# Relative attention and two experts: corner blocks as the loaded side of their products, turned maxima in the following step

## The chip, the cores and the metric

The kernel runs on 1 core of one Trainium2 chip. The metric is device time in microseconds, as the median of several executions.

## What is computed

The input is `x` with 2 batches of 2048 tokens of 256 features. A layer of attention with relative positions is followed by a mixture of 8 experts of which 2 are used, each with a residual and a layer norm. What the change touches is the attention:

```python
pos = jnp.arange(S)
idx = jnp.clip(pos[None, :] - pos[:, None], -MAX_REL, MAX_REL) + MAX_REL   # MAX_REL = 20
attn1 = jnp.einsum('bhqd,bhkd->bhqk', q, k)
attn2 = jnp.einsum('bhqd,qkd->bhqk', q, rel_k[idx])
attn = jax.nn.softmax((attn1 + attn2) / scale, axis=-1)
w1 = jnp.einsum('bhqk,bhkd->bhqd', attn, v)
w2 = jnp.einsum('bhqk,qkd->bhqd', attn, rel_v[idx])
```

There are 16 heads of 16 features. Further than 20 positions from the diagonal the relative term is one of two constants, so it is folded into two kinds of keys. Only a band around the diagonal needs its own values.

## The kernel before

Four heads make a group, and there are eight groups. A group is worked in four chunks of 512 queries (`QC`), called the first to the fourth chunk here (numbers 0 to 3), and a chunk in 16 steps, one for each tile of 128 keys in a written order (`ORDER`). Of each step:

- `second` (L821) makes the transposed scores of the tile for two heads at a time (L837), "a score pair" below, twice per step. On the diagonal it first puts in the band's own values, `near`, by a transposition (L835). Where the tile is the neighbour of the diagonal it adds a corner block of 32 x 32 of the band by a product of `pick` and `cparts` (L844). ACT takes the exponential of each pair into `pr` (L954).
- `values` (L849, L863) multiplies the exponentials of the step before with the values.
- Jobs (`run_job`, L760) fill up the step. They prepare the chunks to come. A job "m" makes plain scores in one of three banks (L817), from which DVE takes row maxima (L1089, and L1094 with the band added in a window). A job "d" makes rows of the band. A job "r" turns the maxima of a chunk (L780), "the turned maxima". Jobs "w" and "t" finish a group's outputs.

The jobs are laid out by `plan` (L567) from counts per step, and `places_of` (L869) says after how many jobs of its step the two score pairs and the values come. The counts differ with the chunk: `PLAN_B` for the first, `PLAN_C1` for the second, `PLAN_C2` for the third and `PLAN_A` for the fourth. A DVE job waits for PE, and a PE job for DVE to have emptied its bank, so PE is at most three jobs ahead.

After the last "m" job of a chunk (the closing job) DVE splits the maxima into three bf16 parts (`split_rows`, L1128): a reduction (L1132), a cast (L1133), a subtraction (L1134), a cast (L1135) and a subtraction (L1136). The job "r" needs all of them. DVE copies its result (L1098), and SP sends it into a row of `qs` (L636), which the first score pair of the chunk waits for.

The corner blocks come in by SP (`side`, L660 and L662), six loads a chunk. DVE waits for them ahead of the first job with a window (`NEXT`), turns each block of 32 x 32 (`turn_corners`, L1065) into `corner`, and POOL splits that into three bf16 parts on 3 x 32 partitions (`split_corners`, L992, four instructions: L998, L1001, L1005, L1009). POOL does so in the chunk before, at step 11, behind its copies of the band of that step and of those before (`band`, L1023). In the fourth chunk the last such copies belong to step 9.

Of the kernel before, what the change touches and what calls it, by code (L numbers as in the profile page):

```python
# [438 lines left out]
def attention(nc, t):  # L439
# [7 lines left out]
    with ExitStack() as ctx:  # L447
# [4 lines left out]
        vs = sb("vs", [P, 2, QT * HG * VW + 2 * (HP - VW)], F32)  # L452
        near = sb("near", [P, 2, HG * TPC, WIN], F32)
        side = sb("side", [HP * PARTS, 2, HG * TPC, HP], F32)
        corner = sb("corner", [HP * PARTS, 2, HG * TPC, HP], F32)
        cparts = sb("cparts", [HP * PARTS, 2, 2, HG * TPC, HP], BF16)
        pick = sb("pick", [HP * PARTS, 2, P], BF16)
        band_rows = sb("band_rows", [P, 2, 3, RW], F32)
        pr = sb("pr", [P, PRB, HG, CH], F32)
        pw = sb("pw", [P, HG, S], F32)  # L460
# [20 lines left out]
             "rows_copied", "max_taken_off", "load_held",  # L481
             "rel_turned", "rel_added")]
        s_near = [sem(f"near_loaded{i}") for i in range(2)]
        s_side, s_corner, s_split, s_pick = sem("side_loaded"), sem("corner_turned"), sem("corner_split"), sem("pick_ready")
        SIDES = 16 * 2 * PARTS
        s_wrote = [sem(f"rows_written{i}") for i in range(2)]
        block = ctx.enter_context(nc.Block())
# [79 lines left out]
        def plan(counts, *runs):  # L567

            jobs = [(o, at + i, job) for o, at, js in runs for i, job in enumerate(js)]
            steps = []
            for i in range(QT):
                k = counts[min(i, len(counts) - 1)]
                if 1 < len(jobs) <= k and jobs[-1][2][0] == "r":
                    k = len(jobs) - 1
                steps.append([jobs.pop(0) for _ in range(min(k, len(jobs)))])
            assert not jobs, jobs
            return steps

        PLAN_B = plan([4, 4, 5, 5, 6], (0, AT_B + K1, JB[K1:]), (0, AT_C, JC[:EARLY]))
        PLAN_B0 = plan([6], (0, AT_B + len(JWT), JB0), (0, AT_C, JC[:EARLY]))
        PLAN_C1 = plan([4, 5, 5], (0, AT_C + EARLY, JC[EARLY:LATE]))
        PLAN_C2 = plan([5], (0, AT_C + LATE, JC[LATE:]), (1, AT_A, JA[:AHEAD]))
        PLAN_C2_END = plan([5], (0, AT_C + LATE, JC[LATE:]))
        PLAN_A = plan([4] * 8 + [5], (1, AT_A + AHEAD, JA[AHEAD:]), (1, AT_B, JB[:K1]))
        NONE = [[] for _ in range(QT)]

        V_CUT = (TPC, NT)
# [17 lines left out]
        def _(sp):  # L607
# [34 lines left out]
            def load_near(go, qc, last):  # L642

                if last:
                    before, chunks = last
                    hold(s_st, val(before, NST, 2 * QT * chunks))
                i = qc % 2
                done = row_number(ROW_END[qc]) + 1 - (NR if qc == 0 else 0)
                for k in range(2):
                    hold(s_wrote[k], val(go, 32 * (NR // 2), 32 * ((done + 1 - k) // 2)))  # L650
                skew, edge = t["skew"][i], t["side"][i]
                o = skew.offset + P
                sp.dma_start(near[:, i, :, HP:WIN],
                             bass.AP(skew.tensor, o, [[PITCH, P], [SPAN, HG * TPC], [1, WIN - HP]])).then_inc(s_near[i], 16)
                sp.dma_start(near[:, i, :, 0:HP],
                             bass.AP(edge.tensor, edge.offset, [[SIDE, P], [P * SIDE, HG * TPC], [1, HP]])).then_inc(s_near[i], 16)
                if last or qc:
                    hold(s_corner, val(go, QC, qc))
                for j in range(PARTS):
                    sp.dma_start(side[HP * j:HP * j + HP, 0, :, :],  # L660
                                 bass.AP(edge.tensor, edge.offset, [[SIDE, HP], [P * SIDE, HG * TPC], [1, HP]])).then_inc(s_side, 16)
                    sp.dma_start(side[HP * j:HP * j + HP, 1, :, :],  # L662
                                 bass.AP(skew.tensor, o + (P - HP) * PITCH + P, [[PITCH, HP], [SPAN, HG * TPC], [1, HP]])
                                 ).then_inc(s_side, 16)
# [81 lines left out]
        def _(pe):  # L746
# [74 lines left out]
            def second(go, n, pair):  # L821

                qc, kt = step(n)
                wait(pe, s_exp, val(go, NST, 2 * (n - 1) + pair + 1))
                if pair == 0 and n % QT == 0:
                    pe.wait_ge(s_row, val(go, NROW * QC, NROW * (qc + 1)))
                    pe.wait_ge(s_split, val(go, 4 * QC, 4 * (qc + 1)))
                own = TPC * qc <= kt < TPC * (qc + 1)
                if own:
                    pe.wait_ge(s_less, val(go, QC, qc + 1))  # L830
                for h in (2 * pair, 2 * pair + 1):
                    row = TPC * h - TPC * qc
                    if own:
                        place = P * kt - CH * qc
                        mm = pe.transpose(st[:, h, place:place + P], near[:, qc % 2, row + kt, HP:HP + P], ident[:, :])  # L835
                    for i, (a, e, kind) in enumerate(far_pieces(kt, qc)):
                        mm = pe.matmul(st[:, h, a - CH * qc:e - CH * qc], ks[:, kind, h, P * kt:P * kt + P],  # L837
                                       qs[:, qc, h, a - CH * qc:e - CH * qc],
                                       start=(i == 0), stop=True, skip_group_check=True)
                for edge, qt in enumerate((kt + 1, kt - 1)):  # L840
                    if TPC * qc <= qt < TPC * (qc + 1):
                        place = P * qt - CH * qc + edge * (P - HP)
                        for h in (2 * pair, 2 * pair + 1):
                            mm = pe.matmul(st[:, h, place:place + HP], pick[:, edge, :],  # L844
                                           cparts[:, qc % 2, edge, TPC * h + qt - TPC * qc, :],
                                           start=False, stop=True, skip_group_check=True)
                mm.then_inc(s_st, 1)

# [19 lines left out]

            def places_of(mine):  # L869

                kinds = [job[0] for _, _, job in mine]
                if "r" not in kinds:
                    return (1, 2, 4)
                end = kinds.index("r")
                begin = max([k + 1 for k, (_, _, job) in enumerate(mine) if job in CLOSING and k < end], default=min(1, end))
                return (begin, max(begin, end - 1), end)

            def chunk(go, qc, steps):

# [23 lines left out]
            for i, job in enumerate(JA):  # L903
                run_job((0, 0), job, NR0 + i)
            pe.wait_ge(s_ones, 5)
            pe.wait_ge(s_pick, 1 + 2 * PARTS)
            chunk((0, 0), 0, PLAN_B0)
            for g in range(B * NG - 1):
                chunk((0, g), 1, PLAN_C1)
# [61 lines left out]
        def _(pool):  # L971
# [3 lines left out]
            for kind in range(2):  # L975
                for first, end in ((0, V_CUT[kind]), (V_CUT[kind], QT)):
# [1 line left out]
                    pool.memset(vs[:, kind, place:place + HP - VW], 0.0).then_inc(s_ones, 1)  # L978
                    pool.wait_ge(s_ones, 2 + 2 * kind + (first > 0))
                    pool.sem_inc(s_seen, 1)  # L980
            pool.memset(pick[:, :, :], 0.0).then_inc(s_pick, 1)
            pool.wait_ge(s_pick, 1)
            pool.sem_inc(s_seen, 1)
            for j in range(PARTS):
                for edge, place in ((0, P - HP), (1, 0)):
                    rows = slice(HP * j, HP * j + HP)
                    pool.tensor_copy(pick[rows, edge, place:place + HP], t["identb"][rows, rows]).then_inc(s_pick, 1)
                    pool.wait_ge(s_pick, 2 * j + edge + 2)
                    pool.sem_inc(s_seen, 1)
            pool.sem_inc(s_pw, 1)  # L990

            def split_corners(go, qc):  # L992

                done = [val(go, 4 * QC, 4 * qc + i + 1) for i in range(4)]
                parts = cparts[:, qc % 2, :, :, :]
                pool.wait_ge(s_corner, val(go, QC, qc + 1))
                pool.sem_inc(s_seen, 1)
                pool.tensor_copy(parts, corner[:, :, :, :]).then_inc(s_split, 1)  # L998
                pool.wait_ge(s_split, done[0])
                pool.sem_inc(s_seen, 1)  # L1000
                pool.tensor_tensor(corner[0:2 * HP, :, :, :], corner[0:2 * HP, :, :, :], parts[0:2 * HP], ALU.subtract  # L1001
                                   ).then_inc(s_split, 1)
                pool.wait_ge(s_split, done[1])
                pool.sem_inc(s_seen, 1)
                pool.tensor_copy(parts[0:2 * HP], corner[0:2 * HP, :, :, :]).then_inc(s_split, 1)  # L1005
                pool.wait_ge(s_split, done[2])
                pool.sem_inc(s_seen, 1)
                rows = slice(HP, 2 * HP)
                pool.tensor_tensor(parts[rows], corner[rows, :, :, :], parts[rows], ALU.subtract).then_inc(s_split, 1)  # L1009
                pool.wait_ge(s_split, done[3])  # L1010
                pool.sem_inc(s_seen, 1)

# [46 lines left out]
        def _(dve):  # L1059
# [2 lines left out]
                ins.then_inc(s_mc, 1)  # L1062
                dve.wait_ge(s_mc, val(go, 4 * QC, number))

            def turn_corners(go, qc):  # L1065

                dve.wait_ge(s_side, val(go, SIDES * QC, SIDES * (qc + 1)))
                wait(dve, s_split, val(go, 4 * QC, 4 * qc))
                dve.transpose(corner[:, :, :, :].rearrange("p e x q -> p (e x q)"),
                              side[:, :, :, :].rearrange("p e x k -> p (e x k)")).then_inc(s_corner, 1)  # L1070

            def take(go, job, at):
                kind = job[0]
                dve.wait_ge(s_job, val(go, NJ, at + 1))
# [5 lines left out]
                if kind == "m":  # L1080
# [2 lines left out]
                    plain, window = row_pieces(kc, qt)  # L1083
                    place = sum(len(row_pieces(k, qt)[0]) + (row_pieces(k, qt)[1] is not None) for k in range(kc))
                    if job == NEXT[qc]:
                        turn_corners(go, qc)
                        dve.wait_ge(s_near[qc % 2], val(go, 16 * QC, 32 * (qc // 2 + 1)))
                    for a, e in plain:
                        ins = dve.tensor_reduce(mx[:, row, place:place + 1], bank[:, a:e], AX.X, ALU.max)  # L1089
# [664 lines left out]
```

## Time and profile before

| | |
|---|---|
| median of 3 runs | 2748.67 us (2747.48 to 2751.28) |
| profiled execution | 2752.43 us, span 2750.5 us |
| PE busy | 2414.1 us (88%) |
| DVE busy | 1863.2 us (68%) |
| ACT busy | 1316.1 us (48%) |
| POOL busy | 687.7 us (25%) |
| attention loop | about 254 to 2140 us, the experts behind it |

All times are microseconds from the span's start. PE is TensorE's matmuls, PEld its loads of the fixed side, DVE VectorE, ACT ScalarE, POOL GpSimd and SP the queue that issues most transfers. A matmul's end is modelled, so "busy" of PE counts short gaps as work.

### The profile page before, as it was taken

The numbers are of one execution on the slowest core, as the hardware profiler recorded it, in microseconds if no ns is written. First come the engines' busy times: TensorE is split into PE (matmuls) and PEld (weight loads), VectorE is DVE, ScalarE is ACT, GpSimd is POOL, SyncE is SP. The second block draws the span as 40 slices with busy tenths as digits, with TensorE's granted clock in tenths as the row PEclk, the third lists the DMA queues.
The fourth block names the chain that finished last, engine by engine and source line by source line (L and its number), as shares of the span: only waits on it lengthen the run. The fifth ranks groups of instructions, "written<-read, shape, count | busy, mean of one in ns | idle before, by whom it ended". The sixth has DMA issues, their size and how long they took to land. (4 is left out here: it accounts for less than half of the span.)

```text
span 2750.5 us, 45013 instructions
## 1 busy us (share of the span) xinstructions
PE 2414.1 (88%) x16280; PEld 1131.1 (41%) x16280; DVE 1863.2 (68%) x4905; ACT 1316.1 (48%) x1541; POOL 687.7 (25%) x1025
## 2 busy tenths in 40 slices
PE   4837999999899999999999999899999669989998
PEld 2511333433433343343334334333433446656656
DVE  3947887887788888878788877888886243332223
ACT  2511655455456645555564565565456313332222
POOL 1551323232223323222231322223133120000000
PEclk9955999999999999999999999999999879999999
DMA  4983233434423342442334235333422330001000
GB/s 161 283 235 88 64 70 81 85 70 96 96 68 71 83 85 56 106 101 66 69 86 83 56 90 105 77 72 86 82 51 48 76 107 16 8 24 61 8 8 16
DMA packets 459095, 219.64 MB, mean 80 GB/s; under 512 B 246902, under 2 KB 448122, under 8 KB 458874
## 3 DMA queue, kind: packets, MB, share of 16 engines
q1 hardware_dynamic: 367514, 175.71, 27.6%
q10 hardware_dynamic: 91360, 41.05, 5.6%
q8 instruction: 130, 2.13, 0.3%
q14 instruction: 91, 0.75, 0.1%
HBM read 133.22 MB, written 83.02 MB: 79 GB/s over the span
## 5 line engine op out<-in xcount | busy, mean ns | idle before, releaser
L1089 DVE TENSOR_REDUCE mx<-sc_ps 128x1 f32<-128x512 f32 (+5 forms) x2368 | 1255.6, 569 | 302.4 <-PE sc_ps L817 286.2
L954 ACT ACTIVATE pr<-st_ps 128x1024 f32<-128x1024 f32 x1024 | 999.4, 1022 | 781.1 <-PE st_ps L837 512.6
L817 PE MATMUL sc_ps<-ks,qs 96*128 96x512 bf16 (+3 forms) x2432 | 733.4, 364 | 105.9 <-DVE mx L1094 31.1
L837 PE MATMUL st_ps<-qs,ks 99*128 99x512 bf16 (+3 forms) x2304 | 623.4, 353 | 9.1 <-DMA qs<-mt 4.5
L863 PE MATMUL o_ps<-pr,vs 128*32 128x512 f32 (+4 forms) x5120 | 558.4, 527 | 0.5 <-ACT pr L954 0.5
L1029 POOL COPY pw<-pr 32x128 f32<-32x128 f32 (+3 forms) x752 | 230.0, 306 | 1142.9 <-ACT pr L954 1043.0
L817 PEld LDWEIGHTS sc_ps<-ks,qs 96*128 96x128 bf16 x2432 | 199.3, 98 | 623.1 <-DVE mx L1089 258.0
L837 PEld LDWEIGHTS st_ps<-qs,ks 99*128 99x128 bf16 x2304 | 216.0, 100 | 211.6 <-ACT pr L954 82.4
L1478 PE MATMUL hp_ps<-x1t,w1s 128*128 128x512 f32 x512 | 233.2, 609 | 20.7 <-ACT hid L1554 16.5
L1554 ACT ACTIVATE hid<-hp_ps,b1s 128x512 f32<-128x512 f32 x128 | 86.1, 686 | 275.1 <-PE hp_ps L1478 274.9
L1675 DVE SCALAR_TENSOR_TENSOR y<-op_ps,wb,y 128x256 f32<-128x256 f32 x60 | 24.9, 478 | 279.6 <-PE op_ps L1492 279.6
L1492 PE MATMUL op_ps<-w2s,hid 128*128 128x256 f32 x960 | 212.3, 382 | 0.0
L1094 DVE CUSTOM_DVE_ANT_0 near<-sc_ps,near 128x160 f32<-128x160 f32 (+1 forms) x704 | 203.6, 289 | 0.0
L1492 PEld LDWEIGHTS op_ps<-w2s,hid 128*128 128x128 f32 x960 | 184.2, 192 | 32.4 <-issue 7.6
L863 PEld LDWEIGHTS o_ps<-pr,vs 128*32 128x32 f32 x5120 | 110.0, 109 | 188.0 <-issue 131.5
L932 ACT ACTIVATE band_rows<-sc_ps 128x332 f32<-128x332 f32 (+1 forms) x215 | 110.1, 512 | 127.6 <-PE sc_ps L756 113.8
L1018 POOL TENSOR_TENSOR near<-near,mneg 128x2048 f32<-128x2048 f32 x32 | 115.4, 3607 | 205.6 <-PE sc_ps L791 180.1
L1478 PEld LDWEIGHTS hp_ps<-x1t,w1s 128*128 128x128 f32 x512 | 97.5, 194 | 142.7 <-issue 109.0
L835 PE MATMUL st_ps<-ident,near 128*128 128x128 f32 x512 | 141.3, 276 | 1.9 <-ACT pr L954 1.2
L756 PE MATMUL sc_ps<-line,qs 96*128 96x166 bf16 x528 | 75.5, 242 | 43.2 <-DMA qs<-q_parts 30.3
L1396 POOL TENSOR_TENSOR xbeta<-x,rows 128x256 f32<-128x256 f32 x32 | 27.2, 890 | 318.5 <-DVE z L1591 318.5
L844 PEld LDWEIGHTS st_ps<-cparts,pick 96*128 96x128 bf16 x960 | 72.8, 97 | 35.8 <-issue 1.3
(154 smaller groups left out, 1697.6 us busy)
## 6 DMA issues: line engine op xcount, KB each, us to landing
near<-skewed_rows SPq DMA_DIRECT2D x32, 1280.0 KB, 7.4
skewed_rows<-band_rows ACTq DMA_DIRECT2D x98, 220.5 KB, 3.1
skewed_rows<-band_rows ACTq DMA_DIRECT2D x117, 147.0 KB, 2.1
k_parts<-parts SPq DMA_DIRECT2D x64, 192.0 KB, 3.4
qs<-q_parts SPq DMA_DIRECT2D x192, 64.0 KB, 2.8
ks<-k_parts SPq DMA_DIRECT2D x144, 64.0 KB, 2.4
ks<-k_parts SPq DMA_DIRECT2D x48, 192.0 KB, 6.1
v_ones<-vst SPq DMA_DIRECT2D x64, 136.0 KB, 2.3
```

The source lines that it names most:

```text
L817: mm = pe.matmul(bank[:, a - lo:e - lo], qs[0:KR, qc, h, q0:q0 + P], ks[0:KR, kind, h, a:e], start=(i == 0), stop=True, skip_group_check=True)
L835: mm = pe.transpose(st[:, h, place:place + P], near[:, qc % 2, row + kt, HP:HP + P], ident[:, :])
L837: mm = pe.matmul(st[:, h, a - CH * qc:e - CH * qc], ks[:, kind, h, P * kt:P * kt + P], qs[:, qc, h, a - CH * qc:e - CH * qc], start=(i == ...
L863: mm = pe.matmul(ops[HP * h:HP * h + HP, a - CH * qc:e - CH * qc], vs[:, kind, place:place + HP], pr[:, n % PRB, h, a - CH * qc:e - CH * q ...
L932: act.activation(band_rows[:, i, 0:n, :].rearrange("p n w -> p (n w)"), sc[:, at % RING, 0:RW * n], ACT.Copy).then_inc(s_copied, 1)
L954: act.activation(pr[:, n % PRB, 2 * pair:2 * pair + 2, :], st[:, 2 * pair:2 * pair + 2, :], ACT.Exp).then_inc(s_exp, 1)
L1018: pool.tensor_tensor(own, own, mneg[:, :].unsqueeze(2).to_broadcast([P, HG * TPC, P]), ALU.add).then_inc(s_less, 1)
L1029: pool.tensor_copy(pw[a:e, :, lo:lo + m], pr[a:e, n % PRB, :, lo - CH * qc:lo - CH * qc + m]).then_inc(s_pw, 1)
L1089: ins = dve.tensor_reduce(mx[:, row, place:place + 1], bank[:, a:e], AX.X, ALU.max)
L1094: ins = dve.tensor_tensor_reduce(part, bank[:, a:e], part, 1.0, LOWEST, ALU.add, ALU.max, mx[:, row, place:place + 1])
L1478: mm = pe.matmul(hp[:, f % 2, :], w1s[:, k, kk, P * f:P * f + P], x1t[:, b, kk, CH * c:CH * (c + 1)], start=(kk == 0), stop=(kk == KE - 1))
L1492: mm = pe.matmul(op[:, k, i // 2, E * (i % 2):E * (i % 2) + E], hid[:, m % 2, f, P * i:P * i + P], w2s[:, k, f, :], start=(f == 0), stop=( ...
```

## The change

The corner blocks are no longer turned by DVE. POOL splits `side` itself, in place, and writes the parts into a wider `cparts`: for each of the 16 rows of blocks 160 columns, of which the first 32 hold one corner, the last 32 the other, and the 96 between are zero from a memset at the start. A window of 128 columns of it is the fixed side of the product and an identity of 32 columns (`pick`) is the side that streams, so that the product turns the block itself. `corner`, its semaphore and DVE's instruction and its waits are gone; POOL waits for the loads, and SP's next load of `side` waits for POOL's fourth instruction.

In every plan the job "r" is taken out of its step, with all that follows it, and put first in the next one; the jobs left are spread evenly over up to three steps. In that step both score pairs come ahead of "r" and the values behind it. In a step with a closing job the pairs and the values follow it, one job apart, where it is among the first three. Two of the lists of counts are changed too. The last jobs of a chunk then stand so, with S for a score pair, V for the values, m* for the closing job and | between steps:

```
first chunk   before: m S m S m m V m* m | m S S V r m m m m | m S m S m V | S S V
              after:  m m* S m S m V | S S r V m m | m S m S m V | m S m S V
second chunk  before: m m* S m S m V r | m S m S m m V m | m S m S m V | S S V
              after:  m m* S m S m V | S S r V m m | m S m S m V | m S m S m V
third chunk   before: m* S S V r m m m | m S m S m m V m | m S m S V | S S V
              after:  m* S S V | S S r V m m m | m S m S m m V | m S m S m V
fourth chunk  before: m S m S m m V m | m m m* S S V r m | m S m S m m V m | m S m S V
              after:  m m m* S S V | S S r V m m | m S m S m V | m S m S m V
```

```diff
-        corner = sb("corner", [HP * PARTS, 2, HG * TPC, HP], F32)
-        cparts = sb("cparts", [HP * PARTS, 2, 2, HG * TPC, HP], BF16)
-        pick = sb("pick", [HP * PARTS, 2, P], BF16)
+        cparts = sb("cparts", [HP * PARTS, 2, HG * TPC, P + HP], BF16)
+        pick = sb("pick", [HP * PARTS, HP], BF16)
...
+            turned = [i for i, mine in enumerate(steps) if any(job[0] == "r" for _, _, job in mine)]
+            if turned:
+
+                i = turned[0]
+                k = [job[0] for _, _, job in steps[i]].index("r")
+                left = steps[i][k:] + [one for mine in steps[i + 1:] for one in mine]
+                steps[i] = steps[i][:k]
+                each = -(-len(left) // min(QT - 1 - i, 3))
+                for j in range(i + 1, QT):
+                    steps[j], left = left[:each], left[each:]
+                assert not left
             return steps
 
-        PLAN_B = plan([4, 4, 5, 5, 6], (0, AT_B + K1, JB[K1:]), (0, AT_C, JC[:EARLY]))
+        PLAN_B = plan([5, 5, 5, 6], (0, AT_B + K1, JB[K1:]), (0, AT_C, JC[:EARLY]))
...
-        PLAN_A = plan([4] * 8 + [5], (1, AT_A + AHEAD, JA[AHEAD:]), (1, AT_B, JB[:K1]))
+        PLAN_A = plan([4] * 3 + [5], (1, AT_A + AHEAD, JA[AHEAD:]), (1, AT_B, JB[:K1]))
...
-                    hold(s_corner, val(go, QC, qc))
+                    hold(s_split, val(go, 4 * QC, 4 * qc))
...
-                            mm = pe.matmul(st[:, h, place:place + HP], pick[:, edge, :],
-                                           cparts[:, qc % 2, edge, TPC * h + qt - TPC * qc, :],
+                            first = HP * (1 - edge)
+                            mm = pe.matmul(st[:, h, place:place + HP],
+                                           cparts[:, qc % 2, TPC * h + qt - TPC * qc, first:first + P], pick[:, :],
                                            start=False, stop=True, skip_group_check=True)
...
-                kinds = [job[0] for _, _, job in mine]
-                if "r" not in kinds:
-                    return (1, 2, 4)
-                end = kinds.index("r")
-                begin = max([k + 1 for k, (_, _, job) in enumerate(mine) if job in CLOSING and k < end], default=min(1, end))
-                return (begin, max(begin, end - 1), end)
+                if mine and mine[0][2][0] == "r":
+                    return (0, 0, 1)
+                end = [k + 1 for k, (_, _, job) in enumerate(mine) if job in CLOSING]
+                return (end[0], end[0] + 1, end[0] + 2) if end and end[0] < 4 else (1, 2, 4)
...
-            pool.memset(pick[:, :, :], 0.0).then_inc(s_pick, 1)
+            pool.memset(cparts[:, :, :, :], 0.0).then_inc(s_pick, 1)
...
-                parts = cparts[:, qc % 2, :, :, :]
-                pool.wait_ge(s_corner, val(go, QC, qc + 1))
+                parts = cparts[:, qc % 2, :, :].rearrange("p x (n k) -> p n x k", k=HP)[:, 4::-4, :, :]
+                pool.wait_ge(s_side, val(go, SIDES * QC, SIDES * (qc + 1)))
                 pool.sem_inc(s_seen, 1)
-                pool.tensor_copy(parts, corner[:, :, :, :]).then_inc(s_split, 1)
+                pool.tensor_copy(parts, side[:, :, :, :]).then_inc(s_split, 1)
...
-            def turn_corners(go, qc):
-
-                dve.wait_ge(s_side, val(go, SIDES * QC, SIDES * (qc + 1)))
-                wait(dve, s_split, val(go, 4 * QC, 4 * qc))
-                dve.transpose(corner[:, :, :, :].rearrange("p e x q -> p (e x q)"),
-                              side[:, :, :, :].rearrange("p e x k -> p (e x k)")).then_inc(s_corner, 1)
...
-                        turn_corners(go, qc)
```

## Rows read from the trace of the kernel before

**Rows 1.** Busy time by stretch, the loop (us; busy by engine; clock; DMA share, GB/s).
```profile
300.00:2140.00 1840.00, 1689.69 (x13359) 689.33 (x13356) 1480.61 (x3944) 1050.11 (x1183) 530.27 (x884) 0.97 0.36 78
```

**Rows 2.** Waits of PE, 250 to 2140 us (us in total, times, longest).
```profile
PE sc_ps L780 <- DVE mparts L1136: 50.7, 31, 2.7
```

**Rows 3.** Groups by line and shape, DVE, 300 to 2140 us (count, busy, mean ns).
```profile
L1089 DVE TENSOR_REDUCE mx<-sc_ps 128x1 f32<-128x512 f32 x1200 | 767.9, 684 | 225.0 <-PE sc_ps L817 219.2
```

**Rows 4.** Busy time by stretch: one first, second and third chunk, another third.
```profile
729.79:805.22 75.43, 67.63 (x645) 30.60 (x644) 58.86 (x149) 34.32 (x39) 20.56 (x29) 0.95 0.39 77
805.22:859.54 54.32, 50.92 (x376) 20.16 (x376) 46.94 (x131) 34.03 (x39) 17.25 (x29) 1.00 0.30 68
859.54:916.27 56.73, 50.94 (x375) 20.09 (x375) 46.94 (x122) 34.10 (x39) 17.23 (x29) 1.00 0.39 86
614.90:674.57 59.67, 53.98 (x375) 20.68 (x375) 47.22 (x122) 34.21 (x39) 17.23 (x29) 0.94 0.38 81
```

**Rows 5.** The transposition's line (ns: least, median, most; first and last start).
```profile
L1069 DVE STREAM_TRANSPOSE corner<-side x32: 1230/1241/1243, 220.9 to 2096.0; 96x1024 f32<-96x1024 f32 x32
```

**Rows 6.** Busy time by stretch: its step in a second, third and first chunk.
```profile
1069.31:1073.12 3.81, 3.46 (x27) 1.47 (x26) 3.68 (x12) 2.28 (x3) 1.21 (x4) 1.00 0.14 40
1127.57:1132.12 4.55, 3.50 (x33) 1.63 (x31) 4.18 (x17) 2.39 (x4) 1.44 (x5) 1.00 0.14 38
1251.92:1256.81 4.89, 3.96 (x44) 2.29 (x44) 4.76 (x15) 2.39 (x4) 0.58 (x2) 1.00 0.14 36
```

**Rows 7.** Timeline at 220 us, and the line of `near`'s second load.
```profile
220.93 1.24 DVE L1069 STREAM_TRANSPOSE corner<-side 96x1024 f32<-96x1024 f32 x1 [4.99 <-DMA side<-skewed_rows]
...
L655 SPq DMA_DIRECT2D near<-side_rows x32: 1157/1998/7245, 203.2 to 2067.5; - x32
...
DMA to landing us min/median/max: 7.6/7.9/14.0
```

**Rows 8.** Timeline, second chunk (start, us, instruction, idle time before and releaser).
```profile
1086.98 1.94 ACT L954 ACTIVATE pr<-st_ps 128x1024 f32<-128x1024 f32 x2 [2.13 <-PE st_ps L837]
...
1088.53 0.40 DVE L1133 CAST mparts<-mneg 128x16 bf16<-128x16 f32 x1
...
1090.48 0.33 PE L780 MATMUL sc_ps<-identb,mparts 128*16 128x128 bf16 x3 [1.50 <-DVE mparts L1136]
```

**Rows 9.** Timeline, third chunk.
```profile
1143.53 1.14 DVE L1133 CAST mparts<-mneg 128x16 bf16<-128x16 f32 x1
...
1146.21 0.33 PE L780 MATMUL sc_ps<-identb,mparts 128*16 128x128 bf16 x3 [2.66 <-DVE mparts L1136]
```

**Rows 10.** Timeline, first chunk.
```profile
1268.20 1.03 POOL L998 CAST cparts<-corner 96x1024 bf16<-96x1024 f32 x1 [0.26 <-POOL pw L1029]
...
1271.76 0.25 DVE L1132 TENSOR_REDUCE mneg<-mx 128x16 f32<-128x96 f32 x1
...
1273.01 2.05 DVE L1135 CAST mparts<-mrest 128x16 bf16<-128x16 f32 x1
...
1275.42 0.33 PE L780 MATMUL sc_ps<-identb,mparts 128*16 128x128 bf16 x3 [1.98 <-DVE mparts L1136]
```

**Rows 11.** Timeline, fourth chunk.
```profile
1191.71 1.03 POOL L998 CAST cparts<-corner 96x1024 bf16<-96x1024 f32 x1 [0.26 <-POOL pw L1029]
...
1202.75 0.25 DVE L1132 TENSOR_REDUCE mneg<-mx 128x16 f32<-128x96 f32 x1
...
1203.04 0.17 DVE L1133 CAST mparts<-mneg 128x16 bf16<-128x16 f32 x1
...
1203.99 0.33 PE L780 MATMUL sc_ps<-identb,mparts 128*16 128x128 bf16 x3 [0.76 <-DVE mparts L1136]
```

**Rows 12.** Lines of POOL's instructions on blocks and of the corner products.
```profile
L1018 POOL TENSOR_TENSOR near<-near,mneg 128x2048 f32<-128x2048 f32 x32 | 115.4, 3607 | 205.6 <-PE sc_ps L791 180.1 <-DVE mparts L1136 18.8 <-POOL cparts L1009 4.4
L1001 POOL TENSOR_TENSOR corner<-corner,cparts 64x1024 f32<-64x1024 f32 x32 | 68.1, 2127 | 5.8 <-POOL cparts L998 5.8
...
L844 PE MATMUL st_ps<-cparts,pick x960: 176/176/234, 275.7 to 2140.8; 96*128 96x32 bf16 x192
```

More of the change, by code:

```diff
@@ L483, in attention @@
         s_near = [sem(f"near_loaded{i}") for i in range(2)]
-        s_side, s_corner, s_split, s_pick = sem("side_loaded"), sem("corner_turned"), sem("corner_split"), sem("pick_ready")
+        s_side, s_split, s_pick = sem("side_loaded"), sem("corner_split"), sem("pick_ready")
         SIDES = 16 * 2 * PARTS
@@ L905, in _ @@
             pe.wait_ge(s_ones, 5)
-            pe.wait_ge(s_pick, 1 + 2 * PARTS)
+            pe.wait_ge(s_pick, 1 + PARTS)
             chunk((0, 0), 0, PLAN_B0)
@@ L984, in _ @@
             for j in range(PARTS):
[L985 to L989, printed above, removed]
+                rows = slice(HP * j, HP * j + HP)
+                pool.tensor_copy(pick[rows, :], t["identb"][rows, rows]).then_inc(s_pick, 1)
+                pool.wait_ge(s_pick, j + 2)
+                pool.sem_inc(s_seen, 1)
             pool.sem_inc(s_pw, 1)
@@ L994, in split_corners @@
                 done = [val(go, 4 * QC, 4 * qc + i + 1) for i in range(4)]
-                parts = cparts[:, qc % 2, :, :, :]
-                pool.wait_ge(s_corner, val(go, QC, qc + 1))
+                parts = cparts[:, qc % 2, :, :].rearrange("p x (n k) -> p n x k", k=HP)[:, 4::-4, :, :]
+                pool.wait_ge(s_side, val(go, SIDES * QC, SIDES * (qc + 1)))
                 pool.sem_inc(s_seen, 1)
-                pool.tensor_copy(parts, corner[:, :, :, :]).then_inc(s_split, 1)
+                pool.tensor_copy(parts, side[:, :, :, :]).then_inc(s_split, 1)
                 pool.wait_ge(s_split, done[0])
                 pool.sem_inc(s_seen, 1)
-                pool.tensor_tensor(corner[0:2 * HP, :, :, :], corner[0:2 * HP, :, :, :], parts[0:2 * HP], ALU.subtract
+                pool.tensor_tensor(side[0:2 * HP, :, :, :], side[0:2 * HP, :, :, :], parts[0:2 * HP], ALU.subtract
                                    ).then_inc(s_split, 1)
@@ L1004, in split_corners @@
                 pool.sem_inc(s_seen, 1)
-                pool.tensor_copy(parts[0:2 * HP], corner[0:2 * HP, :, :, :]).then_inc(s_split, 1)
+                pool.tensor_copy(parts[0:2 * HP], side[0:2 * HP, :, :, :]).then_inc(s_split, 1)
                 pool.wait_ge(s_split, done[2])
@@ L1008, in split_corners @@
                 rows = slice(HP, 2 * HP)
-                pool.tensor_tensor(parts[rows], corner[rows, :, :, :], parts[rows], ALU.subtract).then_inc(s_split, 1)
+                pool.tensor_tensor(parts[rows], side[rows, :, :, :], parts[rows], ALU.subtract).then_inc(s_split, 1)
                 pool.wait_ge(s_split, done[3])
```

## The prediction

> **What bounds the kernel now.** I read first the table of stretches, then the waits of PE, then single steps in the timeline. Between 300 and 2140 us, the attention loop, PE is busy 1689.7 of 1840 us, DVE 1480.6, ACT 1050.1 and POOL 530.3 [rows 1]. So PE sets the pace with some 8% of idle time, and the question is who causes that idle time. The longest single cause is one instruction: the turned maxima (L780) wait for the split maxima of DVE, 50.7 us in 31 waits [rows 2]. The rest is spread over the rows of scores: a reduction over 512 columns takes DVE 684 ns on the mean [rows 3], so a step with five score jobs costs DVE about 3.3 us, which is as much as PE needs for the same step. Around 10 steps of a chunk are such, and there whatever DVE does besides comes straight out of PE's time.
>
> A second chunk (16 steps) takes 54.3 us and a third 56.7 us at full clock; another third chunk, the same program, takes 59.7 us at a mean clock of 0.94, and the first chunk's mean is 0.95 [rows 4]. That is a second cost, behind the first: the granted clock falls to its lower level (1.2 instead of 2.4 GHz) after PE has stood still for the turned maxima. A mean of 0.94 over 59.67 us is 7.2 us at the lower level, and the chunk is 2.94 us longer: 0.41 us lost for each us at the lower level. Over the 1840 us a mean of 0.97 [rows 1] is some 110 us at that level (92 to 129 by the rounding), which cost 45 us. The Trainium skill, "TensorE: Matmul & The Clock Gate", section "What's actually happening", says that the throttled state is the default and that activity releases it; the trace agrees, as the two third chunks differ in nothing else.
>
> **Part 1, the transposition.** The change takes 32 transpositions of 1241 ns away from DVE [rows 5], 39.7 us of DVE's time. What it is worth is read where it stands. It comes at the first job with a window, in step 7 or 8 of a chunk. In those steps PE idles 0.35 us (second chunk), 1.05 us (third), and 0.93 us (first) (stretch less PE busy) [rows 6], while DVE is busy 3.68 of 3.81, 4.18 of 4.55 and 4.76 of 4.89 us. PE can't be faster than its own work, so I take that idle time as the gain and not 1.24 us. For the fourth chunk I take 0.6 us, between the others. With 8, 8, 8 and 7 such chunks: 2.8 + 8.4 + 7.4 + 4.2 = 22.8 us. The bounds are 0 and 31 x 1.24 = 38.4 us.
>
> At the head it is worth more. DVE stands 4.99 us before the first transposition, waiting for the corner blocks' load, and goes on at 222.2 us. Afterwards it waits for `near` alone, whose second load is issued at 203.2 us and lands after at most 14.0 us, so at 217.2 [rows 7]. DVE paces everything up to the first turned maxima, so the 5.0 us are gained in full (bounds 1.2 and 6.2).
>
> The matmul itself changes sides: the window of `cparts` is loaded (96 x 128, bf16) and `pick` streams through it with 32 columns. Before, `pick` was loaded (96 x 128, bf16) and 32 columns of `cparts` streamed, at 176 ns for each of 960 [rows 12]. Shapes and counts are the same, and in the code the fixed side is named anew for each matmul in either kernel; I cost it at nothing. POOL waits for the load of the blocks instead of for DVE, long over in every chunk but the first, where it starts about 1.3 us sooner. SP's hold waits for POOL's last split instead of DVE's turn; the split ended a chunk earlier. The larger memset is once and lies in POOL's idle time before 222 us.
>
> POOL's three writes to `cparts` now go in runs of 32 elements with gaps. No row shows that form. The nearest are the subtraction over `near`, 2048 elements in runs of 128 at 3607 ns, so 1.76 ns each, and the contiguous one, 1024 at 2127 ns, so 2.08 ns each [rows 12]. Gaps cost nothing there; I take 0, with 0 to +50% as bounds on a split of 6.9 us (two casts of 1.03 [rows 10], two subtractions of 2.13, and the gaps between).
>
> **Part 2, the turned maxima one step later.** They wait for a chain of five small DVE instructions. Two are casts, and these take 0.17 us in the fourth chunk but 0.40, 1.14 and 2.05 us in others [rows 8, 9, 10]: they end as POOL's split instructions end. In the first chunk the split starts at 1268.20 and so ends at 1275.1, and the cast ends at 1275.06. From the chain's start to the turned maxima it is 1.24 us clear of the split (fourth chunk) and 3.66 us inside it (first) [rows 10, 11]. 
>
> The stalls are 1.50 us (second chunk), 2.66 (third), 1.98 (first) and 0.76 (fourth) [rows 8 to 11]. In the new order both score pairs of the next step, some 0.6 us of PE each, come ahead of the turned maxima. They wait for the exponentials of the step before, two in 1.94 us [rows 8].
> - Second chunk: the products with the values end 1.5 us before 1090.48. The exponentials end at 1088.92, so the two pairs run until about 1090.1 and 0.4 us of stall is left. Gain 1.0 us x 8 = 8.0.
> - Third chunk: the pairs take about 1.0 of the 2.66 us. 1.6 us is left. Gain 1.0 x 7 = 7.0.
> - First chunk: besides, the job counts bring the closing job from fifth of step 12 to second, so three jobs or 2.1 us nearer to POOL's split, which hangs on step 11. Before, DVE's chain began 3.56 us after the split [rows 10]; it would begin 1.5 us after, wait for the second and the third split instruction, until 4.8 us after the split's start, with the turned maxima 3.5 us behind the chain's start, of which the values and the two pairs cover 1.8: stall 1.7. Gain 0.3 x 7 = 2.0 (bounds -0.5 and 2 each).
> - Fourth chunk: the closing job comes five jobs nearer to the split, which hangs on step 9 there. The chain began 11.0 us after the split [rows 11]; less 5 x 0.65 it is 7.8, and the split lasts 6.9. It stays clear by 0.9 us, and the stall goes: 0.76 x 7 = 5.3.
>
> Together 22.3 us, between 5 and the 50.7 of the rows. What is late next is the sending of the row: DVE's copy, three DMAs of SP and their landing, about 4 us. Two steps of 2 to 3 us and a set of values lie between that and the next chunk, so it is covered, except in the last group, where the steps carry no jobs: +1 us, once. Spreading the jobs over the last three steps moves work from DVE-full steps to others, but five jobs a step from step 3 on fill DVE in the fourth chunk: I take 0 for both, -5 to +7 as bounds.
>
> **Part 3, the clock.** It fell after stalls of 1.5 to 2.7 us with other small gaps beside them. The second chunk's goes, and the first's and third's shrink to 1.7 and 1.6 us. With a stall of 1.5 us the second chunk lost its clock only now and then (the one from 805 us has a mean of 1.00 [rows 4]). I take it that four tenths of the low time stay: 0.6 x 45 = 27 us gained, bounds 0 and 45.
>
> **The sum.** 5.0 + 22.8 + 22.3 - 1 + 27 = 76.1 us. The profiled execution took 2752.4 us (a span of 2750.5 and 1.9 around it), which is 3.8 above the median of the runs; so 2676 of its own, and some 2673 to 2676 as a median. I say 2675.
>
> **Rivals.**
> - *The stalls shrink but the clock stays low, and POOL's split catches the fourth chunk* (0.20). The margin there is 0.9 us; if it is gone the chain lasts as in the first chunk and leaves 1.7 us of stall instead of 0: 7 x 1.7 = 12 us. For: the third and first chunks keep over 1.5 us. Against: the second, with as much, mostly kept its clock. 2675 + 27 = 2702, up to 2714. By the skill's page on SBUF such a chain would be held for whole instructions of POOL, which is that case.
> - *The first and third chunks come clear too* (0.20): DVE arrives early enough to slip a cast between two split instructions. All 50.7 us and nearly all of the clock: 5 + 23 + 45 + 40 = 113, so 2638.
> - *The idle time only moves* (0.09): DVE is the full engine in enough steps that the gaps come back before the next score job; only the head and a third of the rest stay: 2725. For: PE and DVE need the same in a five-job step. Against: 1840 less DVE's 1481 leaves DVE much room. Its outer end is no change (0.03).
> - *Slower* (0.04): POOL's gapped writes cost much more. With every instruction twice as long the split lasts 14 us, the chain in all four chunks waits for instructions of 2.1 and 4.2 us, up to 6.5 us, and the stall is 4.5 us in 28 chunks, 126 against 51 us: 75 more, less 28 for the transpositions, so about 2800. It decides from some 2.7 us of added stall a chunk. Against: the gapped row above.
>
> **Chances.** The forecast holds 0.47 with 2655 to 2695. Low end 2638 and high end 2714 leave out about 2 in 10. A measurement here can tell 0.2%, 5.5 us, from no change: faster 0.93, same 0.03, slower 0.04.
>
> **What would show it.** The wait of L780 falls from 50.7 to about 25 us: near zero in the fourth chunk, 0.4 in the second, 1.6 to 1.7 in the others. DVE loses some 40 us of busy time and its idle time grows. The mean clock of the loop goes from 0.97 to about 0.99. POOL's split stays at 6.9 us. DVE's wait at 216 us shrinks to some 1.3 us. I am wrong if the split's instructions grow, if the chain in the fourth chunk takes over 1.2 us, if the next chunk's first scores wait for the rows, or if low-clock stretches stand where no stall is.

## The result and the profile after

The changed kernel takes 2709.7 us (2705.7 to 2713.7, four runs) against 2748.1 us: a ratio of 0.9868 with a 95% interval from 0.9834 to 0.9902. That is faster by 38 us, where 73 us had been forecast. The time lies outside the forecast's range of 2655 to 2695 us, though inside the outer ends of 2638 and 2714 us, and the gain is about half of the one forecast. The profiled execution took 2705.7 us.

The stretch of the loop, shorter now, and one group's four chunks in their order, as in [rows 1, 4] (us; busy by engine; clock; DMA share, GB/s):

```profile
300.00:2094.00 1794.00, 1661.64 (x13304) 687.29 (x13300) 1448.64 (x3890) 1047.04 (x1178) 528.06 (x878) 0.98 0.36 80
...
712.00:784.08 72.08, 66.21 (x645) 31.04 (x644) 58.40 (x148) 34.55 (x39) 20.61 (x29) 0.95 0.40 81
784.08:836.52 52.44, 50.59 (x377) 20.20 (x376) 46.02 (x130) 34.03 (x39) 17.32 (x29) 1.00 0.31 71
836.52:890.80 54.28, 50.57 (x376) 20.07 (x375) 45.96 (x121) 34.11 (x40) 17.32 (x29) 1.00 0.39 90
890.80:950.73 59.93, 53.09 (x370) 20.38 (x369) 43.53 (x121) 34.04 (x38) 13.41 (x27) 0.94 0.36 86
```

The first chunk got shorter by 3.4 us, the second by 1.9 and the third by 2.5. The fourth is the surprise. In the kernel before, the same group's fourth chunk was this:

```profile
916.27:970.09 53.82, 49.83 (x370) 19.81 (x371) 44.48 (x122) 34.04 (x39) 13.36 (x27) 1.00 0.41 96
```

It grew by 6.1 us. DVE does less in it, and PE has the same instructions to do and is busy longer because its mean clock is now 0.94. The waits of PE between 250 and 2120 us say why (us in total, times, longest):

```profile
PE sc_ps L790 <- DVE mparts L1136: 30.0, 22, 2.2
PE sc_ps L827 <- DMA ks<-k_parts: 29.2, 14, 3.4
PE sc_ps L827 <- DVE mx L1089: 20.2, 75, 0.4
```

The wait of the turned maxima (L790 now) fell from 50.7 us [rows 2] to 30.0. The second line is new at that size: PE waits for the keys of the next group, twice in each of seven groups. For the kernel before that line read:

```profile
PE sc_ps L817 <- DMA ks<-k_parts: 4.8, 6, 1.5
```

The timeline of the fourth chunk of the changed kernel shows the two places, in steps 5 and 9 counted from 0 (start, us, instruction, idle time before it; either view begins just after the first of SP's six loads):

```profile
905.99 2.34 SPq L630 DMA_DIRECT2D ks<-k_parts  x5
...
911.85 0.38 PE L827 MATMUL sc_ps<-ks,qs 96*128 96x512 bf16 x1 [2.19 <-DMA ks<-k_parts]
912.15 1.68 PE L874 MATMUL o_ps<-pr,vs 128*32 128x512 f32 x8
...
924.01 2.62 SPq L630 DMA_DIRECT2D ks<-k_parts  x5
...
928.62 0.38 PE L827 MATMUL sc_ps<-ks,qs 96*128 96x512 bf16 x1 [2.59 <-DMA ks<-k_parts]
...
929.95 1.94 PE L874 MATMUL o_ps<-pr,vs 128*32 128x448 f32 x16
```

SP may load the first 512 keys of the next group only when the scores of this group have read the old ones (a hold on step 4 in `load_first`), and the last 512 after step 8. It issues six loads each time, and PE stands at its job until they land. Behind both waits the clock falls to its lower level: one step's products with the values take 1.68 and 1.94 us, where they take 1.07 us at full clock. Over all groups the fourth chunks have 41 us at the lower level; before they had none.

### The profile page after: what moved, and what is told of

Its sections match the earlier page's. It is cut to its first block and busy times, and to the rows that moved or that the text cites. A ratio compares the mean times of both kernels' runs of the same rounds, so it can differ in the third digit from the quotient of the medians.

```text
span 2703.9 us, 44975 instructions
## 1 busy us (share of the span) xinstructions
PE 2389.9 (88%) x16280; PEld 1130.4 (42%) x16280; DVE 1834.4 (68%) x4873; ACT 1317.8 (49%) x1541; POOL 693.3 (26%) x1022
## 5 line engine op out<-in xcount | busy, mean ns | idle before, releaser
L827 PE MATMUL sc_ps<-ks,qs 96*128 96x512 bf16 (+3 forms) x2432 | 724.4, 361 | 103.3 <-DMA ks<-k_parts 29.2
L847 PE MATMUL st_ps<-qs,ks 99*128 99x512 bf16 (+3 forms) x2304 | 613.9, 349 | 9.1 <-DMA qs<-mt 4.6
L855 PEld LDWEIGHTS st_ps<-pick,cparts 96*128 96x128 bf16 x960 | 73.0, 97 | 36.1 <-issue 1.4
```

Source lines behind the costliest of these rows:

```text
L827: mm = pe.matmul(bank[:, a - lo:e - lo], qs[0:KR, qc, h, q0:q0 + P], ks[0:KR, kind, h, a:e], start=(i == 0), stop=True, skip_group_check=True)
```

## The experiments

All ratios are to the kernel before, with their 95% intervals. The fourth chunk's stretch and the two waits are each run's own. "Low time" is the time of the loop at the lower of the two clock levels, summed over the profiled execution's 32 chunks: 109 us before the change and 90 us after it.

**The fourth chunk's counts put back.**

```diff
-        PLAN_A = plan([4] * 3 + [5], (1, AT_A + AHEAD, JA[AHEAD:]), (1, AT_B, JB[:K1]))
+        PLAN_A = plan([4] * 8 + [5], (1, AT_A + AHEAD, JA[AHEAD:]), (1, AT_B, JB[:K1]))
```

> The changed kernel, with the counts of the fourth chunk put back to four jobs in each of the first eight steps (instead of the first three). Theory: the fourth chunk grew from about 53 to 59 us because its score jobs now reach the keys of the next group before SP has loaded them (14 waits of PE for the load of ks, 29.2 us in all, in steps 5 and 9), and the clock falls behind both waits. Then the waits for ks go below 6 us, the fourth chunk takes about 52 us, and the time is 2655 to 2668 us. Rival: the fourth chunk grew because five jobs a step fill DVE, or because of the order around the turned maxima. Then steps 5 and 9 lose their waits but the chunk stays above 56 us and the time above 2690.

Measured: 2674.3 us, ratio 0.9733 (0.9704 to 0.9761). The same group's fourth chunk and the waits of PE in the loop:

```profile
884.56:938.98 54.42, 49.99 (x370) 19.51 (x369) 43.43 (x121) 33.94 (x39) 13.42 (x27) 1.00 0.40 96
...
PE sc_ps L790 <- DVE mparts L1136: 29.9, 22, 2.2
...
PE sc_ps L827 <- DMA ks<-k_parts: 6.0, 6, 1.4
```

The wait for the keys is back at 6.0 us and the clock at 1.00, while the turned maxima are as in the changed kernel. A fifth job in each of steps 3 to 7 had cost 35 us: 23 us of waits, and the clock behind them (low time 39 us here, none of it in the fourth chunks). The time is over the expected 2655 to 2668: this chunk came to 54.4 us and not to 52, no shorter than before the change (53.8). The rival, a full DVE, would have left it above 56.

**Half the way.** Four jobs in each of the first five steps, `[4] * 5 + [5]`.

> A dose between the changed kernel and the one with the fourth chunk's old counts: four jobs in each of the first five steps. The job that needs the keys comes two jobs later against SP's loads than in the changed kernel. Theory (waits for ks): the wait falls from 29 us to between 10 and 20, and the time lies between the two, at 2680 to 2695 us. Rival (a matter of the total number of jobs in the middle steps): nearly no change from 2708.

Measured: 2689.4 us, ratio 0.9799 (0.9766 to 0.9832), with the wait in between:

```profile
PE sc_ps L827 <- DMA ks<-k_parts: 18.8, 14, 2.4
```

Three doses, waits of 6.0, 18.8 and 29.2 us, and times of 2674, 2689 and 2710 us: the time follows the wait at 1.2 to 2 us for each us waited. The middle time is the least certain, as its four times spread from 2683.6 to 2700.8 us; the trace, with the 18.8 us, is that of the first. A rival by which only the number of jobs in the middle steps counts expected about 2708.

**The corner blocks alone.** The new `cparts`, `pick` and POOL's split, with the plan, the counts and the places of the kernel before.

> The kernel before with part 1 alone: no transposition by DVE, POOL splits the loaded blocks, cparts is the fixed side. Counts and order of the jobs as before. Theory of the prediction: 5 us at the head and 0.35 to 1.05 us a chunk, in all 28 us, so 2720 us; the waits for the split maxima stay at about 50 us and the clock's falls stay. Rival: DVE is the full engine, and each of the 32 transpositions counts whole: 45 us, so 2703. Other rival: the gain only moves, 2740.

Measured: 2725.9 us, ratio 0.9917 (0.9888 to 0.9947), so 23 us (15 to 31 by the interval); 28 was forecast. One group's second chunk and PE's wait for the split maxima:

```profile
793.89:847.80 53.91, 50.84 (x376) 20.19 (x376) 45.88 (x130) 34.03 (x38) 17.30 (x29) 1.00 0.31 68
...
PE sc_ps L779 <- DVE mparts L1127: 51.2, 31, 2.7
```

The second chunk gained 0.4 us of the 1.24 us that left DVE, as PE's idle time in the transposition's step had said (0.35). The fourth chunks gained next to nothing: 407.3 us in all eight groups before, 406.8 here, where 4.2 us had been taken. The stall of the turned maxima did not move. The rival that counts DVE's time whole (45 us) is out, and so is the one by which the gain only moves (2740 us).

**The new plan alone.** The other half: DVE still turns the blocks.

> The kernel before with part 2 alone: the new plan, counts and places; DVE still turns the blocks. If the two parts add up, its gain is that of both (38 us) less that of part 1 (theory 28), so about 2738 us, with the fourth chunk at 59 us or more. Rival: the parts need each other (DVE's transposition in the five-job steps costs its full 1.24 us): slower than the kernel before, over 2750.

Measured: 2731.4 us, ratio 0.9932 (0.9913 to 0.9950), so 18 us; 10 was expected. PE waits for the keys here too (27.3 us, 12 times), so that wait comes from the new plan and not from the corner blocks. The two halves add up to 41 us, against 38 for both together: within the noise they neither need nor hinder each other.

**POOL's split at step 7.** The changed kernel with one number changed:

```diff
-                    if i == 11 and following:
+                    if i == 7 and following:
                         split_corners(*following)
```

> The changed kernel, with POOL's split of the corner blocks at step 7 of a chunk instead of step 11, so that it is over when DVE's chain of casts runs. Theory: the two casts are held up by POOL's split instructions. Then both take 0.17 us in every chunk, the chain 1.1 us instead of 2.1, 2.8 and 3.8, the wait of the turned maxima falls from 32 to under 6 us, and the clock no longer falls in step 13 of the first chunk: about 20 us of stall and 8 to 15 us of clock, so 2670 to 2685 us. Rival: the chain is late because DVE still has score jobs to do, and it stays at 2706; or POOL's copies of the band, now behind the split, keep ACT waiting, and it is slower than 2715.

Measured: 2670.6 us, ratio 0.9713 (0.9685 to 0.9740). First the chain of the changed kernel in a first chunk, DVE's and POOL's lines:

```profile
1009.00 1.03 POOL L1006 CAST cparts<-side 96x1024 bf16<-96x1024 f32 x1 [0.27 <-POOL pw L1037]
1009.75 0.25 DVE L1132 TENSOR_REDUCE mneg<-mx 128x16 f32<-128x96 f32 x1
1010.04 0.17 DVE L1133 CAST mparts<-mneg 128x16 bf16<-128x16 f32 x1
1010.22 2.12 POOL L1009 TENSOR_TENSOR side<-side,cparts 64x1024 f32<-64x1024 f32 x1 [0.18 <-POOL cparts L1006]
...
1012.50 1.03 POOL L1013 CAST cparts<-side 64x1024 bf16<-64x1024 f32 x1 [0.17 <-POOL side L1009]
1012.61 0.95 DVE L1136 TENSOR_TENSOR mparts<-mrest,mparts 128x16 bf16<-128x16 f32 x1
1013.71 0.27 PE L790 MATMUL sc_ps<-identb,mparts 128*16 128x128 bf16 x2 [2.15 <-DVE mparts L1136]
```

and between them:

```profile
1010.25 2.12 DVE L1134 TENSOR_TENSOR mrest<-mneg,mparts 128x16 f32<-128x16 f32 x1
1012.40 0.17 DVE L1135 CAST mparts<-mrest 128x16 bf16<-128x16 f32 x1
```

Then the five lines of the chain with the split at step 7 (ns: least, median, most):

```profile
L1132 DVE TENSOR_REDUCE mneg<-mx x32: 252/253/254, 244.1 to 2037.9; 128x16 f32<-128x96 f32 x32
L1133 DVE CAST mparts<-mneg x32: 174/174/176, 244.4 to 2038.2; 128x16 bf16<-128x16 f32 x32
L1134 DVE TENSOR_TENSOR mrest<-mneg,mparts x32: 174/175/176, 244.6 to 2038.4; 128x16 f32<-128x16 f32 x32
L1135 DVE CAST mparts<-mrest x32: 174/174/176, 244.8 to 2038.6; 128x16 bf16<-128x16 f32 x32
L1136 DVE TENSOR_TENSOR mparts<-mrest,mparts x32: 174/175/176, 245.0 to 2038.8; 128x16 bf16<-128x16 f32 x32
```

All 32 chains run clear, every instruction at its least. The wait of the turned maxima is no longer among the loop's waits, and the gain over the changed kernel is 39 us. That settles the cause: instructions of 0.17 us that stand behind POOL's of 1 and 2 us. The time is at the fast end of the expected 2670 to 2685. The clock came back in part: low time fell from 45 to 27 us in the first chunks, but in the whole loop only from 90 to 85 (in a trace of 2678.2 us), as the wait for the keys is still in it (32.4 us).

**Both edits.**

> The changed kernel with both edits: the fourth chunk's old counts and POOL's split at step 7. If the two causes (waits for the keys, casts held up by the split) are separate, the gains add up: 32 to 40 us and 32 to 38 us off the changed kernel's 2708, so 2633 to 2643 us, with no wait for the split maxima in the loop and almost no low clock there. If they share the same clock falls, the sum is smaller: 2650 to 2660.

Measured: 2627.8 us, ratio 0.9557 (0.9537 to 0.9576), the fastest of all. Its loop and its four chunks:

```profile
300.00:2016.00 1716.00, 1628.61 (x13341) 679.24 (x13334) 1406.74 (x3893) 1048.10 (x1182) 522.92 (x876) 1.00 0.38 84
...
695.20:763.30 68.10, 63.16 (x645) 30.05 (x644) 55.49 (x148) 34.53 (x40) 20.55 (x29) 1.00 0.41 85
763.30:815.14 51.84, 50.52 (x377) 20.17 (x376) 45.03 (x130) 34.03 (x38) 17.25 (x29) 1.00 0.32 72
815.14:867.89 52.75, 50.50 (x376) 20.04 (x375) 44.21 (x121) 34.10 (x39) 17.25 (x29) 1.00 0.43 92
867.89:922.19 54.30, 49.99 (x370) 19.52 (x369) 43.44 (x121) 33.93 (x38) 13.38 (x27) 1.00 0.41 96
```

The gains of the two edits over the changed kernel, 35 and 39 us, add up to 74; 82 was measured, 5 us under the expected 2633 to 2643. The clock's mean in the loop is 1.00, with 12 us of low time.

**The early split without the new order.** The corner blocks' half and the split at step 7, with the plan, counts and places of the kernel before.

> The kernel before with part 1 and POOL's split at step 7, without part 2: turned maxima in the closing step, old counts. Theory: the stall of the turned maxima is made of the casts' delay first, and only then of the order. The chain is 1.1 us everywhere, the stalls fall from 0.76, 1.99, 1.51 and 2.66 us to about 0.8, 0, 0.5 and 0.9 us, the clock keeps high, and the time is 2645 to 2665 us, against the 2726 us of part 1 alone. Rival: the order counts as well, since DVE has nothing queued behind the maxima: 2680 or more.

Measured: 2649.3 us, ratio 0.9637 (0.9618 to 0.9656). The stall that is left:

```profile
PE sc_ps L779 <- DVE mparts L1127: 15.8, 22, 0.9
```

Moving the split is worth 77 us here (2725.9 to 2649.3), twice what the whole change did. The new order and the first chunk's new counts, on top of it and with the fourth chunk's old counts, are worth another 22 us. The stall of 15.8 us goes with them; that it is the larger part of the 22 is likely but not shown by itself.

**The first chunk's old counts,** on top of both edits: `[4, 4, 5, 5, 6]` for `[5, 5, 5, 6]` in `PLAN_B`.

> As the run with both edits, and the first chunk's counts back to those of the kernel before (4, 4, 5, 5, 6 instead of 5, 5, 5, 6). Theory: in the changed kernel the first chunk idles 2.2 us in step 2, where three outputs' jobs come close together, against 1.3 us before; with the old counts that idle time is smaller but the closing job comes later. The two cancel: within 5 us of the run with both edits. Rival: the later closing job leaves the chunk's last steps short of cover: over 10 us slower.

Measured: 2633.5 us, ratio 0.9581 (0.9562 to 0.9600). The interval overlaps with that of both edits (0.9537 to 0.9576), but all four times (2632.6 to 2635.0) lie above all four of both edits (2624.5 to 2628.6), and the first chunk takes 68.8 us instead of 68.1 in the traces. So the new counts there are a small gain, of some 5 us; the rival of over 10 us is out.

## Why the forecast gain was twice the measured one

- **The head** was right in kind; its size is not shown. In the changed kernel's trace DVE goes on at 217.41 us (217.2 forecast) after 0.77 us of idle time, and the first exponential starts at 249.39 instead of 254.00 us, 4.6 us earlier. But the seven other traces without the transposition have it anywhere from 251.2 to 255.5 us; in them DVE goes on only at 219.2 to 223.2 us, in six after a wait for `near`. The middle of the seven starts, 251.5, makes 2.5 us of the 5.0.
- **The transposition** was right in kind and a little high in size: 28 us forecast with the head, 23 measured by itself. The fourth chunk's 0.6 us, taken "between the others" and read from no row, did not come. Gaps in POOL's writes and the exchanged sides of the product cost nothing, as taken. In the changed kernel:

```profile
L855 PE MATMUL st_ps<-pick,cparts x960: 176/176/234, 270.2 to 2095.6; 96*128 96x32 bf16 x192
L1006 POOL CAST cparts<-side x32: 1033/1033/1062, 220.9 to 2065.5; 96x1024 bf16<-96x1024 f32 x32
L1009 POOL TENSOR_TENSOR side<-side,cparts x32: 2117/2129/2137, 222.2 to 2066.7; 64x1024 f32<-64x1024 f32 x32
```

- **The turned maxima** came out nearly as worked out: 50.7 to 30.0 us, where some 25 to 28 was meant. The fourth chunk's stall is gone, with more room than forecast: its chain begins about 10 us after the split, where 7.8 had been worked out. The second's and third's shrank to 0.54 and 1.47 us (0.4 and 1.6 forecast). The first chunk missed: 0.3 us of gain forecast, but its stall went from 1.98 to 2.15 us. Its chain began 0.75 us after the split and not 1.5. So its first cast slipped through and the subtraction behind it was held for the whole of POOL's second instruction. The page "SBUF — State Buffer" of the Trainium skill, "Who interferes with whom", lists a DVE instruction with two SBUF inputs beside the casts, and the trace agrees (2.12 us for L1134 against 0.17 clear). The prediction spoke of the casts alone.
- **The step that failed** is the sentence that spreading the jobs costs nothing, "I take 0 for both, -5 to +7 as bounds". It weighed DVE's load in the fourth chunk and named the row of the maxima as what is late next. It didn't ask what the moved jobs themselves wait for. They read keys that SP may load only after steps 4 and 8, and at the new counts they come before the load. That cost 35 us, as much as the shortfall: with the old counts the kernel takes 2674.3 us, where 2675 had been forecast for the change. That these two agree to the microsecond is luck. With the old counts the fourth chunks take 407.5 us over all groups against 407.3 before, where 9.5 us had been forecast from the transposition and the maxima, and the head gave less than 5. The other chunks gave more: 84 us in that run's trace (2667.4 us), of which some 28 go with the clock, against 36 worked out without the clock.
- **The clock** rose in the loop from 0.97 to 0.98, not to 0.99, for the same reason. Low time went from 61 to 45 us in the first chunks, from 10 to 0 in the second and from 38 to 3 in the third, but from 0 to 41 in the fourth, behind the waits for the keys. At 0.41 us for each us of low time, the prediction's own price, the 19 us less are 8 us gained and not 27. Four falls in the first chunks seem to come from the new counts too: they follow two waits of 0.87 and 1.14 us in step 2, for outputs that DVE has not finished (L1124), and with that chunk's old counts no such wait is over 0.8 us. With the fourth chunk's old counts 39 us of low time are left, so that the clock's term comes out at 28 us, and the mean is 0.99:

```profile
300.00:2056.00 1756.00, 1642.71 (x13344) 682.93 (x13343) 1452.79 (x3914) 1048.51 (x1181) 530.84 (x881) 0.99 0.37 82
```

- Of the **rivals**, the first comes nearest, in time (2702 to 2714) and in its first half: the stalls shrank and the clock stayed low. But it kept the clock low by the stalls of the first and third chunks and put a loss into the fourth through POOL's split, from which that chunk stayed clear. None names the keys.

## What to carry to other kernels

Before jobs are moved forward in a written order, go through what each of them reads and find the hold that lets its load start; a job list that only just meets its loads has no room to move. When small instructions of DVE vary in time from 0.17 to over 2 us, put POOL's timeline beside them and move POOL's block elsewhere: one number was worth 39 us in the changed kernel, as much as the whole change, and 77 us with the old plan. And price a stall of PE with the clock that it costs behind it.

## What the runs showed of the hardware

- DVE's casts and its subtraction of two SBUF inputs on 128 x 16 elements take 0.17 us alone and up to 2.05 and 2.12 us when a POOL instruction of 2.1 us is under way. In the lines above the held instruction ends within 0.1 us of POOL's, and the chain's reduction (0.25 us) never grew, also where it began during a POOL instruction.
- TensorE's clock fell to its lower level 22 times in the changed kernel's loop: 18 times at or just behind a stall of 1.3 to 3.4 us for the keys or the maxima, four times at or behind the second of two stalls, of 0.87 and 1.14 us. At the lower level a step's products with the values took up to 1.94 us instead of 1.07. With both edits, where PE waits 6.3 us for the keys and never for the maxima, 12 us of low time are left of 109. A long stall isn't the only way down: with the early split and the old order three falls come with no stall of PE above 0.7 us near them.
- A matmul of 32 columns takes 176 ns at the median whether the 32 columns are the data and the identity is loaded, or the other way round.
